# A decoder layer on eight cores: the depthwise convolution as products of 64 by 64 quarters on TensorE

## The chip, the cores and the metric

The kernel runs on the 8 cores of one Trainium2 chip. Each core does one batch element of 512 tokens by 256 features and exchanges nothing with the others. The metric is the device time of the slowest core in microseconds (us).

## The reference

One decoder layer with layer norms ahead of three parts, and each part added to its input:

```python
x = x + attn(layernorm(x))          # 16 heads of 16; causal, weights (q.k/4)**2 over their sum
x = x + gelu(h @ ctx.T) * (h @ ctx.T) @ ctx      # h = layernorm(x); ctx 512 x 256 of this batch element
x = x + ffn(layernorm(x))

def ffn(x):                                       # 256 -> 1024 -> 256
    h = bit_linear(x, w1)                         # rows rounded to 8 bits, weights to -1, 0, 1
    h = depthwise_conv1d(h, conv_w, conv_b)       # 3 taps along the 512 tokens, own weights per channel
    h = silu(h)
    return bit_linear(h, w2)                      # again scaled by each token's largest magnitude
```

The change concerns the convolution with its bias and silu, and the order of the whole program.

## The kernel before

The kernel is written engine by engine: each engine has its own list of steps, and the order in each list is written out by hand or by a search; semaphores hold the engines together. Tokens lie in four tiles of 128. The attention, the context part and the first half of the feed-forward part (`norm1_transpose` to `ffn_up`) work by tile `t`; all products but those of the quantised feed-forward weights are fp32. `scores` uses the array of TensorE in four strips of 32 rows, `sum_values` in four strips of 32 columns, so that four products run at a time; each fp32 product shows up as two records.

The hidden layer of 1024 channels lies as `NF` = 8 blocks of 128 channels on the partitions, tokens along the free dimension, in the tile `hs` with one column of padding on each side. `up_scaled` on VectorE writes it from the up product. The convolution goes by `WINDOW` `w` of about 128 tokens, in which a window ends one token ahead of its tile's end, and by pairs `i` of blocks. There are two ways for a pair. In `PE_PAIRS` stand the pairs that go through TensorE: `convolve` multiplies each block three times, shifted by one token each time, with a 128 by 128 diagonal matrix of one tap's weights (`diags`, made by GpSimd in `tap_diagonal`), and `silu_of_product` on ScalarE takes bias and silu from PSUM block by block. The other pairs go through `centre_tap` on ScalarE (centre tap and bias), `left_taps` and `right_taps` on VectorE and `silu` on ScalarE for both blocks at once. Of 16 pairs (4 windows by 4) 8 go each way; none of window 0 goes through TensorE.

Behind that come the magnitudes (`magnitudes`, ScalarE), their maximum over the channels by folding (`fold_pair`, `fold_to_one`, `max_of_last_pair`, `fold_last`, VectorE), a transpose on TensorE (`hidden_max_rows`), the maximum per token (`token_max`) and its inverse, spread again over the partitions by TensorE (`spread_hidden_scales`, `s2B_copy`); then `scale_hidden` on VectorE and `round_hidden` on ScalarE (pairs of `ROUNDED_ON_ACT`, two passes) or VectorE (one pass), the down product `ffn_down` and the last sum `finish`, whose rows SyncE stores.

`PSUM` has 8 banks; the third argument of TensorE's steps is the bank, the fourth is what must have been read out of it before. ScalarE must load another function table whenever it goes from gelu to silu or back. The functions as the profile's lines have them:

Of the kernel before, what the change touches and what calls it, by code (L numbers as in the profile page):

```python
# [5 lines left out]
def decoder_layer(nc, x, ctx_rows, ctx_cols, w_qk, w_v, w_o, w_up, conv_w, conv_b, w_down, out):  # L6
# [13 lines left out]
    L, D = x.shape  # L20
# [3 lines left out]
    HALF = L // 2  # L24
    KD = D // P
# [27 lines left out]
    PE_PAIRS = ((), (0, 2, 3), (0, 2), (0, 2, 3))  # L53
    ROUNDED_ON_ACT = [(0, 1), (0, 2), (1, 0), (1, 1), (1, 2), (1, 3), (2, 0), (2, 2), (3, 0), (3, 2)]
    DIAG_BLOCKS = sorted({2 * i + n for pairs in PE_PAIRS for i in pairs for n in range(2)})

    with ExitStack() as stack:
# [6 lines left out]
        def each(name, count=T):  # L64
# [14 lines left out]
        cb = sb("cb", [P, NF])  # L79
        wsum = sb("wsum", [P, 2])  # L80
# [51 lines left out]
        am = sb("am", [P, L])  # L132
        mx4, mq4 = sb("mx4", [P, WINDOWS, 2]), sb("mq4", [P, WINDOWS, 2])
# [45 lines left out]
            sem("centre_ready"), sem("left_ready"), sem("conv_ready"), sem("silu_ready"))  # L179
        diag_ready, conv_in_psum = sem("diag_ready"), sem("conv_in_psum")  # L180
# [38 lines left out]
        def tapped(w, f):  # L219
            return TAPPED.index((w, f)) + 1  # L220

# [21 lines left out]
        def _(sp):  # L243
# [7 lines left out]
            for s in (1, 0):  # L251
                for k in range(KD):
# [22 lines left out]
        def _(pool):  # L275
# [18 lines left out]

            def tap_diagonal(f, tap):
                if f == DIAG_BLOCKS[0] and tap == 0:
                    pool.wait_ge(conv_loaded, 32)
                    pool.wait_ge(consts_ready, 3)
# [30 lines left out]
            mask(1, 0)  # L329
            tap_diagonal(0, 0)  # L330
            mask(1, 1)
# [3 lines left out]
            tap_diagonal(1, 1)  # L335
            rstd(1, 0)
            tap_diagonal(1, 2)
            tap_diagonal(4, 0)
            tap_diagonal(4, 1)
            tap_diagonal(4, 2)  # L340
            mask(2, 0)
            mask(2, 1)
# [5 lines left out]
            tap_diagonal(6, 2)  # L348
            tap_diagonal(7, 0)
            tap_diagonal(7, 1)  # L350
            tap_diagonal(7, 2)
            mask(3, 0)
            rstd(2, 0)
            mask(3, 1)
            rstd(1, 1)
            rstd(1, 2)
# [7 lines left out]
        def _(act):  # L364
# [5 lines left out]
            def sum_weights(w):  # L370

                act.wait_ge(raw_loaded[w], 16)
# [82 lines left out]
            def centre_tap(w, f):  # L455
# [3 lines left out]
                if w == 0 and f == 0:  # L459
                    act.wait_ge(conv_loaded, 32)  # L460
# [6 lines left out]
            def silu(w, i):  # L467
                a, b = WINDOW[w]
                act.wait_ge(conv_ready, tapped(w, 2 * i + 1))
# [22 lines left out]
            def silu_of_product(w, i, bank):  # L492
# [27 lines left out]
            xn1T_copy(1, 7)  # L520
            v_copy(0, 4)
            xn1T_copy(2, 5)
            xn1T_copy(3, 6)
            square(0, 1, 0, 1)
            split_heads(1, 7)
            split_heads(2, 4)
            split_heads(3, 5)
            v_copy(1, 6)
            oT_copy(0, 7)
            k_copy(1, 4)  # L530
            square(1, 0, 1, 0)
            square(1, 1, 1, 1)
            k_copy(3, 4)
            onT_copy(0, 6)
            k_copy(2, 7)
            square(1, 0, 0, 0)
            square(1, 1, 0, 1)
            v_copy(2, 4)
            v_copy(3, 6)
            square(2, 0, 2, 0)  # L540
            square(2, 1, 2, 1)
            oT_copy(1, 7)
            xn2T_copy(0, 5)
            square(2, 0, 0, 0)
            square(2, 1, 0, 1)
            gelu(0, 0, 6)
            gelu(0, 1, 7)
            square(2, 0, 1, 0)
            square(2, 1, 1, 1)
            onT_copy(1, 5)  # L550
            square(3, 0, 3, 0)
            square(3, 1, 3, 1)
            oT_copy(2, 7)
            square(3, 0, 0, 0)
            square(3, 1, 0, 1)
            xqT_copy(0, 6)
            onT_copy(2, 7)
            square(3, 0, 1, 0)
            square(3, 1, 1, 1)
            xn2T_copy(1, 6)  # L560
            centre_tap(0, 0)
            centre_tap(0, 1)
            centre_tap(0, 2)
# [898 lines left out]
```

## Time and profile before

| | us |
|---|---|
| median of 3 runs | 96.03 (95.07 to 96.15) |
| the profiled execution, its own time | 95.81 |
| its span on the slowest core (core 1) | 94.0 |
| spans of the eight cores | 92.1 to 94.0 |
| TensorE busy | 85.8 (91%) |
| ScalarE busy | 70.6 (75%) |
| VectorE busy | 67.6 (72%) |
| GpSimd busy | 26.4 (28%) |

The span runs from the first to the last instruction of a core, and the time of an execution lies about 1.8 us above the longest span. PE is TensorE's products, PEld its weight loads, DVE is VectorE, ACT is ScalarE, POOL is GpSimd. The granted clock of TensorE was 1.00 on core 1 throughout. Products overlap in the records, so that the busy time of a group and the mean of one record are not its price in a stream; the distance from its first start to the start of the next group is.

### The profile page before, as it was taken

The page shows a single profiled execution, that of the slowest core. Times are in us where ns is not written, and L with a number is a line of the kernel's source. Part 1 is how long each engine was busy: PE and PEld are TensorE (multiplying, and loading weights), DVE is VectorE, ACT ScalarE, POOL GpSimd, SP SyncE. Part 2 cuts the span into 40 slices and gives each one's busy share as a digit, 9 for nine tenths or more (in the row PEclk, how much of TensorE's full clock was granted, in tenths as well). Part 3 has the DMA queues.
Part 4 walks back from the last instruction along what each step waited for, and adds up shares of the span by engine and source line. Part 5 has one row for each costly group of instructions (what it writes and reads, how often), then busy time and mean ns, then how long its engine had stood idle before and what let it go on. Part 6 is the DMA issues. An engine that isn't in the chain of part 4 may idle for free.

```text
span 94.0 us, 2573 instructions; the slowest of 8 cores (92.1 to 94.0 us)
## 1 busy us (share of the span) xinstructions
PE 85.8 (91%) x959; PEld 72.3 (77%) x959; DVE 67.6 (72%) x210; ACT 70.6 (75%) x161; POOL 26.4 (28%) x53
## 2 busy tenths in 40 slices
PE   4979899999999999999999999999999998956770
PEld 4949779798777787796769977878999997933350
DVE  2418306339960069997689938989999999999990
ACT  6061369748877778467799999758999999999920
POOL 6546326103998990092202000222002000000000
PEclk9999999999999999999999999999999999999999
DMA  1699999940000000000000000000000000000014
GB/s 48 142 254 205 278 315 332 313 134 0 0 0 7 0 0 7 0 3 14 0 0 0 7 0 0 7 0 0 0 0 0 7 3 0 0 0 3 0 63 167
DMA packets 4685, 5.43 MB, mean 58 GB/s; under 512 B 576, under 2 KB 4160, under 8 KB 4672
## 3 DMA queue, kind: packets, MB, share of 16 engines
q1 hardware_dynamic: 4672, 5.26, 19.4%
q8 instruction: 8, 0.13, 0.6%
q14 instruction: 5, 0.04, 0.1%
HBM read 4.73 MB, written 0.52 MB: 56 GB/s over the span
## 4 chain that ended last, share of the span: by engine, by line
PE 72%; ACT 21%; issue 2%; DVE 1%; POOL 0%; ACTq 0%; POOLq 0%
PE psum L1125 36%; PE psum L1176 11%; PE psum L1238 6%; PE psum L1193 6%; PE psum L1137 4%; PE psum L1130 3%; ACT act_out L464 3%; ACT A L422 3%; ACT hq L479 3%; ACT act_out L477 2%; PE psum L1300 2%; PE psum L1202 2%; ACT hs L490 2%; ACT act_out L470 1%; ACT L470 1%
## 5 line engine op out<-in xcount | busy, mean ns | idle before, releaser
L422 ACT ACTIVATE A<-psum 128x1024 f32<-128x1024 f32 x20 | 19.7, 1024 | 7.8 <-PE psum L1176 7.3
L280 POOL TENSOR_TENSOR rs<-ve,neg_half 128x1 f32<-128x1 f32 x12 | 6.8, 566 | 28.1 <-DVE ve L663 28.1
L292 POOL TENSOR_SCALAR_AFFINE_SELECT A<-A 128x1024 f32<-128x1024 f32 x8 | 9.5, 1189 | 15.7 <-ACT A L422 15.7
L1125 PE MATMUL psum<-hs,diags 128*128 128x128 f32 (+1 forms) x96 | 11.8, 276 | 0.4 <-issue 0.4
L1176 PE MATMUL psum<-qT,kT 32*128 32x256 f32 x160 | 11.5, 399 | 0.5 <-ACT qT L386 0.4
L1125 PEld LDWEIGHTS psum<-hs,diags 128*128 128x128 f32 x96 | 11.3, 192 | 0.6 <-issue 0.5
L1125 PE MATMUL psum<-xn1T,wqk 128*128 128x128 f32 x64 | 9.9, 318 | 0.5 <-ACT xn1T L403 0.5
L1125 PEld LDWEIGHTS psum<-xn1T,wqk 128*128 128x128 f32 x64 | 9.1, 226 | 1.4 <-ACT xn1T L403 0.9
L1176 PEld LDWEIGHTS psum<-qT,kT 32*128 32x128 f32 x160 | 7.5, 184 | 2.8 <-issue 2.0
L1193 PE MATMUL psum<-A,V 128*32 128x128 f32 x320 | 9.6, 274 | 0.0
L1193 PEld LDWEIGHTS psum<-A,V 128*32 128x32 f32 x320 | 8.5, 110 | 1.1 <-issue 1.0
L1125 PE MATMUL psum<-xn2T,ctxT 128*128 128x128 f32 x64 | 8.3, 280 | 0.2
L1238 PE MATMUL psum<-ctxR,gT 128*128 128x256 f32 x32 | 8.4, 392 | 0.0
L1125 PEld LDWEIGHTS psum<-xn2T,ctxT 128*128 128x128 f32 x64 | 7.5, 191 | 1.0 <-ACT xn2T L439 0.7
L767 DVE TENSOR_SCALAR den<-psum 128x16 f32<-128x16 f32 x4 | 0.7, 175 | 9.7 <-PE psum L1202 9.7
L738 DVE TENSOR_REDUCE wsum<-act_out 128x1 f32<-128x2048 f32 x2 | 4.6, 2282 | 4.3 <-DMA act_out<-w_up 4.3
L464 ACT ACTIVATE act_out<-hs,cb,cw 128x127 f32<-128x127 f32 (+2 forms) x16 | 6.9, 509 | 0.0
L299 POOL TENSOR_TENSOR diags<-ident,cw 128x128 f32<-128x128 f32 x18 | 6.6, 399 | 0.0
L904 DVE TENSOR_TENSOR act_out<-act_out,s2B 128x256 f32<-128x256 f32 (+2 forms) x16 | 6.4, 420 | 0.0
L1238 PEld LDWEIGHTS psum<-ctxR,gT 128*128 128x128 f32 x32 | 5.5, 190 | 1.1 <-issue 0.6
L1300 PE MATMUL psum<-w_dn_q,hq 128*128 128x256 bf16 x32 | 4.7, 274 | 1.8 <-ACT hq L479 1.4
L490 ACT ACTIVATE hs<-act_out 128x256 f32<-128x256 f32 (+2 forms) x15 | 6.0, 436 | 0.0
(104 smaller groups left out, 172.0 us busy)
## 6 DMA issues: line engine op xcount, KB each, us to landing
act_out<-w_up SPq DMA_DIRECT2D x1, 1024.0 KB, 9.9
act_out<-w_down SPq DMA_DIRECT2D x1, 1024.0 KB, 13.9
x_in<-x SPq DMA_DIRECT2D x4, 128.0 KB, 3.9
wqk_raw<-w_qk SPq DMA_DIRECT2D x4, 128.0 KB, 3.6
ctxT<-ctx_cols SPq DMA_DIRECT2D x1, 512.0 KB, 11.3
ctxR<-ctx_rows SPq DMA_DIRECT2D x1, 512.0 KB, 12.1
out<-xn SPq DMA_DIRECT2D x4, 128.0 KB, 1.9
wv<-w_v SPq DMA_DIRECT2D x1, 256.0 KB, 6.7
```

The source lines that it names most:

```text
L280: pool.tensor_tensor(rs[n][:, t:t + 1], ve[n][:, t:t + 1], neg_half[:, t:t + 1], ALU.pow).then_inc(rstd_ready[n], 1)
L292: pool.affine_select(out=own, in_=own, compare_op=ALU.is_ge, fill=0.0, base=0, pattern=[[0, SIDE], [1, P]], channel_multiplier=-1).then_in ...
L299: pool.tensor_tensor(diag(f, tap), ident[:, :], cw[:, f, tap:tap + 1].to_broadcast([P, P]), ALU.mult).then_inc(diag_ready, 1)
L422: act.activation(A[:, group(t, side) % RING, j, :], psum[:, 2 * buf:2 * buf + 2, :].rearrange("p a n -> p (a n)"), ACT.Square, scale=QSCAL ...
L464: act.activation(cv[:, f, a:b], hs[:, f, a + 1:b + 1], ACT.Identity, scale=cw[:, f, 1:2], bias=cb[:, f:f + 1]).then_inc(centre_ready, 1)
L490: act.activation(parts(w, 2 * i, 2), act_out[:, 2 * i:2 * i + 2, a:b], ACT.Abs).then_inc(abs_ready[w], 1)
L904: dve.tensor_tensor(act_out[:, 2 * i:2 * i + 2, a:b], act_out[:, 2 * i:2 * i + 2, a:b], s2B[:, a:b].unsqueeze(1).to_broadcast([P, 2, b - a ...
L1125: ins = pe.matmul(dst, lhsT, rhs, start=(n == 0), stop=(n == len(pairs) - 1))
L1176: ins = pe.matmul(psum[:, bank + r, m * 2 * P:(m + 1) * 2 * P], kT[row:row + ROWS, j, m, :], qT[row:row + ROWS, t, m, :, :].rearrange("p e ...
L1193: ins = pe.matmul(psum[32 * a:32 * a + 32, bank, g * P:(g + 1) * P], V1[:, j, GROUP * g + a, :], A[:, slot, j, at:at + P], start=(j == 0), ...
L1238: ins = pe.matmul(psum[:, bank, 0:D], gT[:, t % 2, c, :], ctxR[:, c, :], start=(c == 0), stop=(c == NC - 1))
L1300: ins = pe.matmul(psum[:, bank, 0:D], hq[:, f, t * P:(t + 1) * P], w_dn_q[:, f, :], start=(f == 0), stop=(f == NF - 1))
```

## The change

All 16 pairs go through TensorE. In `convolve` each product of a diagonal block of 128 by 128 becomes two products of 64 by 64: the upper half of the channels and the lower half. For the first block of a pair the halves stay where they are; for the second one the upper half is written to the lower partitions of PSUM and the other way round, so that the four products of a tap use four different quarters of the array. Every second block of the hidden layer lies with its halves swapped from there on; so its biases (`cb_swapped`) and its down weights are loaded swapped, in two and four loads in place of one. A block of a pair has a bank of its own. GpSimd makes the diagonals of all 8 blocks (24 in place of 18). The lists of all engines are in another order, from a short search. Steps for taps on GpSimd are added but not used (`POOL_TAPS` is empty).

```diff
-    PE_PAIRS = ((), (0, 2, 3), (0, 2), (0, 2, 3))
-    ROUNDED_ON_ACT = [(0, 1), (0, 2), (1, 0), (1, 1), (1, 2), (1, 3), (2, 0), (2, 2), (3, 0), (3, 2)]
+    PE_PAIRS = ((0, 1, 2, 3), (0, 1, 2, 3), (0, 1, 2, 3), (0, 1, 2, 3))
+    ROUNDED_ON_ACT = [(0, 0), (1, 1), (1, 2), (1, 3), (2, 0), (2, 3), (3, 0), (3, 2)]
+    SWAPPED = len(PE_PAIRS[0])
+    RAW_PARTS = (16, 64 if SWAPPED == 4 else 80)
...
-            sp.dma_start(w_raw[:, KD * F:2 * KD * F].rearrange("p (f n) -> p f n", f=NF),
-                         w_down.rearrange("(f p) n -> p f n", p=P)).then_inc(raw_loaded[1], 16)
+            down = w_raw[:, KD * F:2 * KD * F].rearrange("p (g e n) -> p g e n", e=2, n=D)
+            down_rows = w_down.rearrange("(g e h p) n -> e h p g n", e=2, h=2, p=HP)
+            for e in range(2):
+                for h in range(2):
+                    to = HP * (h ^ e)
+                    sp.dma_start(down[to:to + HP, 0:SWAPPED, e, :], down_rows[e, h, :, 0:SWAPPED, :])\
+                        .then_inc(raw_loaded[1], 16)
...
+            for to in (0, HP):
+                sp.dma_start(cb_swapped[to:to + HP, :], conv_b[HP - to:2 * HP - to, :]).then_inc(conv_loaded, 16)
...
# silu_of_product, ScalarE
-                    ins = act.activation(act_out[:, f, a:b], psum[:, bank, n * HALF:n * HALF + b - a],
-                                         ACT.Silu, bias=cb[:, f:f + 1])
+                    ins = act.activation(act_out[:, f, a:b], psum[:, bank + n, 0:b - a], ACT.Silu,
+                                         bias=(cb_swapped if n else cb)[:, f:f + 1])
...
# convolve, TensorE
-                for n in range(2):
-                    f = 2 * i + n
-                    ins = product(psum[:, bank, n * HALF:n * HALF + b - a],
-                                  [(diag(f, tap), hs[:, f, a + tap:b + tap]) for tap in range(3)])
+                for tap in range(3):
+                    for n in range(2):
+                        f = 2 * i + n
+                        for r in (0, HP):
+                            to = HP - r if n else r
+                            ins = pe.matmul(psum[to:to + HP, bank + n, 0:b - a], diag(f, tap)[r:r + HP, r:r + HP],
+                                            hs[r:r + HP, f, a + tap:b + tap], start=(tap == 0), stop=(tap == 2))
```

The new lists from the first convolution on (arguments cut to tile or window and part; TensorE, then the ends of ScalarE's and VectorE's):

```
TensorE: ... sum_values(3) xqT_transpose(0) context_down(1,1) o_rows(3) ffn_up(0,0) ffn_up(0,1) context_up(2,0)
  onT_transpose(3) context_up(2,1) wo_product(3) convolve(0,0) (0,1) (0,2) (0,3) norm2_transpose(3) xqT_transpose(1)
  context_down(2,0) ffn_up(1,0) ffn_up(1,1) context_up(3,0) context_up(3,1) context_down(2,1) context_down(3,0)
  context_down(3,1) hidden_max_rows(0) convolve(1,0) (1,1) (1,2) (1,3) xqT_transpose(2) spread_hidden_scales(0)
  ffn_up(2,0) ffn_up(2,1) xqT_transpose(3) convolve(2,0) (2,1) (2,2) ffn_up(3,0) hidden_max_rows(1) ffn_up(3,1)
  convolve(2,3) (3,0) (3,1) spread_hidden_scales(1) convolve(3,2) hidden_max_rows(2) convolve(3,3) ffn_down(0,0)
  spread_hidden_scales(2) ffn_down(0,1) hidden_max_rows(3) ffn_down(0,2) spread_hidden_scales(3) ffn_down(0,3) ...
ScalarE, around window 0: ... gelu(2,1) silu_of_product(0,0) magnitudes(0,0) silu_of_product(0,1) (0,2)
  magnitudes(0,1) silu_of_product(0,3) xqT_copy(1) xn2T_copy(3) magnitudes(0,2) (0,3) gelu(3,0) gelu(3,1)
  silu_of_product(1,0) ...
VectorE, early: ... split_heads(1) sum_weights(0) weight_mean(0) round_weights(0) clip_weights(0,1) split_heads(2)
  sum_weights(1) denominator(0) ...
VectorE, end: ... s2B_copy(1) scale_hidden(1,0) scale_hidden(1,1) fold_pair(3,1) token_max(2) round_hidden(1,0)
  fold_pair(3,2) token_clip(2) fold_to_one(3) token_inverse(2) max_of_last_pair(3) token_undo(2) fold_last(3)
  scale_hidden(1,2) scale_hidden(1,3) token_max(3) scale_hidden(2,0) token_clip(3) scale_hidden(2,1) token_inverse(3)
  scale_hidden(2,2) (2,3) round_hidden(2,1) (2,2) scale_hidden(3,0) token_undo(3) scale_hidden(3,1) (3,2)
  round_hidden(3,1) scale_hidden(3,3) finish(0) round_hidden(3,3) finish(1) finish(2) finish(3)
```

## Rows read from the trace of the kernel before

**Rows 1.** The page: engine totals, TensorE and transfers in 40 slices (tenths busy).
```profile
PE 85.8 (91%) x959; PEld 72.3 (77%) x959; DVE 67.6 (72%) x210; ACT 70.6 (75%) x161; POOL 26.4 (28%) x53
...
PE   4979899999999999999999999999999998956770
...
DMA  1699999940000000000000000000000000000014
```
**Rows 2.** Waits of TensorE, the longest: us in total, times, longest one.
```profile
PE psum L1300 <- ACT hq L479: 1.4, 3, 0.5
```
**Rows 3.** Timeline of TensorE, windows 1 and 2: start, us, line, count.
```profile
71.59 1.06 PE L1125 MATMUL psum<-xqT,w_up_q 128*128 128x128 bf16 x16
72.48 2.90 PE L1125 MATMUL psum<-hs,diags 128*128 128x128 f32 x24
75.22 0.28 PE L1250 MATMUL psum<-identb,xq 128*128 128x128 bf16 x2
```
**Rows 4.** Timeline of TensorE behind the last convolution, and of VectorE in the tail.
```profile
82.85 0.38 PE L1281 MATMUL psum<-ident,am 128*128 128x128 f32 x2
...
84.25 0.43 DVE L866 TENSOR_REDUCE hs<-act_out 128x129 f32<-128x258 f32 x1
...
87.01 1.09 DVE L904 TENSOR_TENSOR act_out<-act_out,s2B 128x256 f32<-128x256 f32 x3
...
89.78 1.88 DVE L919 SCALAR_TENSOR_TENSOR xn<-psum,sdq,x 128x256 f32<-128x256 f32 x4
```
**Rows 5.** Timeline of TensorE at value sums (L1193) and scores (L1176).
```profile
17.66 1.08 PE L1193 MATMUL psum<-A,V 128*32 128x128 f32 x32
18.67 1.16 PE L1125 MATMUL psum<-xn1T,wqk 128*128 128x128 f32 x8
...
37.80 1.15 PE L1176 MATMUL psum<-qT,kT 32*128 32x256 f32 x16
38.88 2.83 PE L1193 MATMUL psum<-A,V 128*32 128x128 f32 x96
41.69 1.15 PE L1176 MATMUL psum<-qT,kT 32*128 32x256 f32 x16
```
**Rows 6.** Groups of instructions: count, busy us, mean ns of one, idle before.
```profile
L464 ACT ACTIVATE act_out<-hs,cb,cw 128x127 f32<-128x127 f32 (+2 forms) x16 | 6.9, 509 | 0.0
L501 ACT ACTIVATE act_out<-psum,cb 128x128 f32<-128x128 f32 (+1 forms) x16 | 5.1, 379 | 0.2 <-PE psum L1125 0.2
L841 DVE SCALAR_TENSOR_TENSOR act_out<-hs,cw,act_out 128x127 f32<-128x127 f32 (+2 forms) x16 | 5.0, 346 | 0.0
L848 DVE SCALAR_TENSOR_TENSOR act_out<-hs,cw,act_out 128x127 f32<-128x127 f32 (+2 forms) x16 | 4.9, 345 | 0.0
L470 ACT ACTIVATE act_out<-act_out 128x254 f32<-128x254 f32 (+2 forms) x8 | 3.3, 427 | 0.0
L299 POOL TENSOR_TENSOR diags<-ident,cw 128x128 f32<-128x128 f32 x18 | 6.6, 399 | 0.0
```
**Rows 7.** Timeline of TensorE around the second norm of tiles 2 and 3.
```profile
56.55 1.03 PE L1238 MATMUL psum<-ctxR,gT 128*128 128x256 f32 x4
57.41 0.75 PE L1130 MATMUL psum<-ident,xn 128*128 128x128 f32 x4
58.27 1.16 PE L1125 MATMUL psum<-xn2T,ctxT 128*128 128x128 f32 x8
```
**Rows 8.** The chain that ended last, where ScalarE goes from gelu to silu.
```profile
53.81 1.28 ACT L470
...
55.10 0.41 ACT act_out L470
```
**Rows 9.** Groups of instructions by form, between the rounded rows and the hidden layer.
```profile
L832 DVE TENSOR_TENSOR hs<-psum,sB 128x512 f32<-128x512 f32 x8 | 5.3, 685 | 0.1
...
L451 ACT ACTIVATE xqT<-psum 128x256 bf16<-128x256 bf16 x4 | 1.6, 390 | 0.0
```
**Rows 10.** Timeline of VectorE at the second sum of weights.
```profile
23.48 2.28 DVE L738 TENSOR_REDUCE wsum<-act_out 128x1 f32<-128x2048 f32 x1
```

More of the change, by code:

```diff
@@ L24, in decoder_layer @@
     HALF = L // 2
+    HP = 64
     KD = D // P
@@ L220, in tapped, with on_vector @@
             return TAPPED.index((w, f)) + 1
+        def on_vector(w, f):
+            return [k for k in TAPPED if (k[0], k[1] // 2) not in POOL_TAPS].index((w, f)) + 1
         def convolved(w, i):
@@ L610, in _ @@
-            silu_of_product(1, 3, 5)
-            quantised_rows(3)
-            magnitudes(1, 3)
-            centre_tap(2, 6)
-            centre_tap(2, 7)
-            xqT_copy(3, 7)
-            silu_of_product(2, 0, 3)
-            silu(2, 1)
-            silu_of_product(2, 2, 0)
+            gelu(3, 0, 7)
+            gelu(3, 1, 4)
+            silu_of_product(1, 0, 6)
+            magnitudes(1, 0)
+            silu_of_product(1, 1, 2)
+            quantised_rows(2)
+            magnitudes(1, 1)
@@ L953, in _ @@
             norm(1, 0)
[L954 to L960 removed]
+            add_attention(1, 5)
+            stats(1, 1)
+            moments(1, 1)
+            variance(1, 1)
+            norm(1, 1)
             round_weights(1)
             clip_weights(1, 1)
[L963 removed]
+            denominator(2, 7)
+            invert_denominator(2)
+            divide(2, 7)
             clip_weights(1, 2)
+            gate(0, 0, 4)
+            gate(0, 1, 6)
+            gate(1, 0, 7)
+            gate(1, 1, 4)
+            add_attention(2, 6)
+            stats(1, 2)
+            moments(1, 2)
+            variance(1, 2)
+            add_mix(0, 5)
+            norm(1, 2)
             stats(2, 0)
@@ L1003, in _ @@
             divide(3, 0)
-            add_mix(1, 7)
+            up_scaled(0, 0, 1)
+            up_scaled(0, 1, 2)
+            gate(2, 0, 3)
+            variance(2, 1)
+            centre3(1)
+            row_max(1)
+            gate(2, 1, 6)
+            row_clip(1)
+            add_attention(3, 5)
+            row_inverse(1)
+            stats(1, 3)
+            row_undo(1)
+            moments(1, 3)
+            row_scale(1, 1)
+            variance(1, 3)
+            round_rows(1)
+            norm(1, 3)
@@ new lines, in _ @@
+            row_clip(2)
+            token_max(0, 1)
+            row_inverse(2)
+            stats(2, 3)
+            row_scale(2, 1)
+            moments(2, 3)
+            round_rows(2)
+            variance(2, 3)
+            token_clip(0)
+            centre3(3)
+            row_undo(2)
+            row_max(3)
+            token_inverse(0)
+            row_clip(3)
+            token_undo(0)
+            row_inverse(3)
+            fold_pair(1, 1)
+            row_scale(3, 1)
+            row_undo(3)
@@ L1119, in free @@
             def free(after):
-                if after:
-                    pe.wait_ge(*after)
+                for semaphore, value in after:
+                    pe.wait_ge(semaphore, value)
             def product(dst, pairs):
@@ L1131, in transpose_row, with keep_warm @@
                 return ins
-            def keep_warm(products, bank, after=None, operand=identb):
+            def keep_warm(products, bank, after=(), operand=identb):
                 free(after)
```

605 lines of the change are left out of this document (283 added, 322 removed).

## The prediction

> **What bounds the kernel now.** I read the engines' shares and their slices first [rows 1]: TensorE is busy 91% of a 94.0 us span, and from its fourth slice to the 35th it stands at 8 or 9 tenths. Busy is not proof, so I went to its waits [rows 2]: the longest sum, 1.4 us, belongs to the down product in the tail. Then I measured TensorE's stream by starts: what a group costs is the distance to the start of the next group. A pair of blocks of the convolution, 6 fp32 products seen as 12 records, costs 1.37 us (two pairs in 75.22 - 72.48 = 2.74 us) [rows 3], 114 ns a record and no gap. So from about 11 us to the end of the last convolution at 82.85 us the kernel goes as fast as TensorE's program goes. After that VectorE is the bound: from the maximum of the last pair of blocks (84.25) to the end of the four finishing sums (89.78 + 1.88 = 91.66) its operations follow one another nearly without a hole [rows 4]. So the time is: the last convolution's end T = 82.85, then 8.8 us to VectorE's end, then 94.0 - 91.66 = 2.3 us for the last store. The profiled execution took 95.81 us for its span of 94.0; the median of the runs is 96.03. I add my sum to the median.
>
> **The products of quarters.** 8 pairs on TensorE become 16. Before, 8 x 1.37 = 11.0 us. Afterwards a pair is 3 taps x 2 blocks x 2 halves = 12 products, 24 records, of a quarter of the array each, and four in a row use four different quarters. No quarter is in the trace, but two other tilings are. The value sums use four strips of 32 columns with 128 moving columns, as the convolution has: 32 records cost 18.67 - 17.66 = 1.01 us, 96 cost 41.69 - 38.88 = 2.81 [rows 5]. The slope is 1.80 / 64 = 28.1 ns a record, a quarter of the 114 ns of the whole array, and 0.11 us is fixed for a run of them. At that price a pair is 24 x 28.1 = 0.67 us, 16 pairs 10.8 us, and the order in the diff makes six uninterrupted runs (windows 0 and 1 whole; three pairs; three pairs; one; one), 0.7 us: 11.5 us, +0.5. The scores, four strips of 32 rows, cost 38.88 - 37.80 = 1.08 us for 16 records of 256 columns, 33.8 ns per 128 columns [rows 5]: 24 x 33.8 x 16 = 13.0, with the runs 13.7, +2.7. Downwards, four abreast without any fixed part is 10.8, -0.2. I take +0.5, as the value sums have the same 128 columns and the price of a record is the whole array's by four. So twice the convolution is bought for about the same TensorE time, and the engine that bounds the kernel is not relieved.
>
> **What is taken off ScalarE and VectorE.** 16 centre taps (6.9 us) and 8 silus of pairs (3.3) go, 16 silus of single blocks (5.1) come: ScalarE -5.1 us. 16 left and 16 right taps go: VectorE -9.9 us [rows 6]. The new order hands some of ScalarE's copies and roundings to VectorE, so that both end up lighter, by less. All of it lies beside TensorE's stream. What a lighter engine can give back there is what TensorE loses in short holes: the four transposes of the second norm at 57.41 take 0.86 us to the next start, where four records at the 114 ns of the convolution would take 0.46 [rows 3, 7]. I count some 2 us of such holes between 11 and 83 us, and credit 1.2.
>
> **What the order costs.** Window 0 had no product before; now four pairs stand in a row, and the ones of window 1 too, so that two chains lose their cover. First: ScalarE's switch from gelu to silu now starts behind the first product of window 0. In the trace it takes 1.28 us and the silu follows 0.01 us later [rows 8]. Then four pairs of silus at 2 x 0.32 us [rows 6] and two magnitudes (passes over 254 columns, as the silu of 0.41 [rows 8]) stand ahead of the copy, 0.39 [rows 9], that the up product of tile 1 waits for: 1.28 + 2.56 + 0.82 + 0.39 = 5.0 us. TensorE has three more pairs (2.0), two rows of transposes (0.5) and one half of a down mix (57.41 - 56.55 = 0.86 [rows 7]) ahead of that product, 3.4 us. That is a hole of up to 1.6 us; as the load may begin while ScalarE still waits for the product, I take the middle, 0.8. The Trainium skill, "ScalarE: Activation LUTs", section "What ACT_TABLE_LOAD costs", adds a drain to the load and has about 2.66 us for a switch; the row here shows 1.28 and no drain, and by the page the hole would be 1.4 us longer and the sum 98.4.
>
> Second: behind window 1's last product the chain to window 2's first runs nearly bare: transposes (0.3), ScalarE's copy (0.39 [rows 9]), half an up product ((72.48 - 71.59) / 2 = 0.45 [rows 3]), VectorE's scaling of it (0.685 [rows 9]) and four handovers, with other work ahead in both queues: 2.3 to 3 us. TensorE has some 1.5 us of its own in it, the up product among it; the earlier order had two pairs of products there (2.74 us [rows 3]). 1.0 taken. The two holes together: 0.5 to 3, taken 1.8.
>
> **The early edits, costed at nothing.** Six more diagonals on GpSimd are 6 x 0.37 = 2.2 us [rows 6], beside an engine busy 28% of the span; ahead of two masks and the second norm's root they would cost what they delay. The down weights come in four loads of 64 partitions and the biases in two more; all loads had landed by the ninth slice, about 21 us [rows 1], and VectorE came to the sum of the down weights at 23.48 [rows 10]; what the new order puts ahead of it and takes away there is about as long. That sum now stands ahead of tile 0's denominator: a load later by more than 2 us would hold tile 0's and 1's attention on VectorE's queue, and TensorE has about 3 us to cover it (a call of scores at 1.08, a value product, rows of transposes). Below nothing neither can go, since neither takes work off TensorE.
>
> **The tail.** One more product of the maximum's rows comes ahead of the last convolution (two transposes, +0.2 on T). Ahead of the maximum of the last pair VectorE has, from the spread of window 1 on, one copy, two scalings (three take 1.09 us, 0.34 from start to start [rows 4]), two folds, a maximum, a rounding and small steps, 2.7 us at 0.34 for a wide one; TensorE has 1.8 us from there to T (two pairs, two transposes): the maximum of the last pair starts at T + 0.9, where it was T + 1.4. Behind it VectorE's list is the old one plus one scaling (0.34) less one small inverse: 7.4 + 0.2 us. So T + 8.5 in place of T + 8.8: -0.3.
>
> **Sum.** +0.5 (quarters) + 0.2 (rows of the maximum) + 1.8 (holes of the order) - 1.2 (holes that close) - 0.3 (tail) = +1.0 us. Predicted: 96.03 + 1.0 = 97.0 us, about 1% slower, which a measurement of this kernel (some 2%) can't tell from no change.
>
> **Rivals.**
> 1. *The quarters don't go four abreast.* The upper and the lower rows of the array write halves of the same PSUM bank here, and nothing in the trace does that: the scores' four row strips write four different banks, and the value sums use all rows. If such products take turns, two go at a time: 24 records x 56 ns = 1.35 us a pair, 21.6 us for 16, +10.6 against 11.0. TensorE being the bound from 11 us on, some 9 of it show: 105 us. This is the slower side; it decides as soon as a run of a pair takes over about 0.9 us. The page "TensorEngine Tiling (Array Packing)" of the Trainium skill, section "Restrictions and Gotchas", speaks for it: different row tiles, it says, cannot access the same PSUM bank simultaneously. No run so far shows whether partitions apart are exempt; the two halves here never share a partition, and this is why I give it little.
> 2. *The relief reaches TensorE.* All of the 2 us of holes closes, the new order makes none: T = 82.85 + 0.7 - 2.0 = 81.5, end 0.3 earlier still: -1.6, 94.4 us, and down to 93.4 if the tail's operations too find VectorE ahead. For it: VectorE loses 9.9 us. Against it: the tail's list on VectorE is no shorter, and TensorE's waits before 83 us are small.
> 3. *The order leaves larger holes.* Both chains above at their long end: +0.5 + 0.2 + 3 - 1.2 - 0.3 = +2.2; with a third hole of the same kind at window 3, or quarters at the scores' price, up to 2 more: 98.2 to 100.4 us. For it: window 0 comes later in the new order, so that its chain meets those of the other windows. Against it: both engines of the chains are lighter.
>
> **How the numbers follow.** Forecast 0.55 (95.5 to 98.0), rival 1 0.08, rival 2 0.2, rival 3 0.17. The range of 8 in 10 leaves out rival 1 and the ends of the other two: 94.2 to 99.6. Faster by over 2% (under 94.1) only by the better half of rival 2: 0.11. Slower by over 2% (over 97.95): rivals 1 and 3 and the forecast's upper edge, 0.3. The rest, 0.59, is within 2%.
>
> **What would show it.** Pairs of window 0 with 24 records in 0.65 to 0.70 us from start to start say four abreast; 1.3 us says rival 1. TensorE holes of about 1 us ahead of the up product of tile 1 and of window 2's first product show the order's price; the last convolution should end at 83.5 to 85. From the maximum of the last pair to the last finishing sum 7.6 us, VectorE full. If instead the last convolution ends before 82 us, my holes were wrong; if VectorE has holes in the tail, the tail's bound was.

## The result

The changed kernel took 97.04 us (median of 19 runs, 96.16 to 98.17), the kernel before 96.22 beside it (19 runs, 95.07 to 98.19): a ratio of 1.0111 with a 95% interval of 1.0074 to 1.0148. The forecast was 97.0 us, 1% slower.

The page of the kernel after, its slowest core: engine totals, and TensorE and transfers in 40 slices, beside [rows 1].
```profile
PE 84.2 (89%) x1247; PEld 69.8 (74%) x1247; DVE 64.5 (68%) x189; ACT 61.6 (65%) x138; POOL 30.7 (32%) x59
...
PE   4956799999699999999999999999999699975780
...
DMA  1489998993000000000000000000000000000024
```
ScalarE lost 9.0 us (70.6 to 61.6), VectorE 3.1 (67.6 to 64.5), and TensorE carries twice the convolution in 1.6 us less busy time. None of it shows in the time. Two things are to be seen in the slices: the transfers last into the tenth slice where they ended in the ninth, and TensorE has a notch in its eleventh.

To see where time went, the same four stages were read from every core of each profile: **A** from the first scores to window 0's first product, **B** from there to the start of the last product of the last convolution (0.1 us ahead of the prediction's T), **C** from there to the maximum of the last pair, **D** from there to the end of the last finishing sum. B, C and D agree between cores within 0.05 us as long as the granted clock holds, so each stands as the median of such cores; where no core's clock held to the end (the two kernels with the centre tap alone), B and C are the median and D is the shortest. Before has no product in window 0, so A and B are one there.

| kernel | A, by core | B | C | D |
|---|---|---|---|---|
| before | A + B: 71.45 to 71.47 on seven cores, 72.34 on one | | 1.52 | 7.40 |
| after | 48.93 to 49.10 on five, 49.37, 50.07, 50.20 | 23.18 | 1.12 | 7.67 |
| second blocks uncrossed | 48.92 to 50.99 | 33.01 | 0.98 | 7.69 |
| whole products | 48.91 to 50.38 | 32.26 | 0.97 | 7.70 |
| one load for the down weights | 48.93 on seven, 49.01 | 23.18 | 1.12 | 7.67 |
| centre tap alone | 48.93 to 50.46 | 22.09 | 1.92 | 8.02 |
| two windows unscaled | 48.93 to 50.85 | 23.18 | 1.12 | 7.37 |
| both of these | 48.97 to 50.96 | 21.38 | 1.77 | 7.34 |

On a core without a loss in A the change is +0.66 up to the last product (48.93 + 23.18 against 71.45) and -0.13 behind it (8.79 against 8.92), +0.5 in all. The measured difference is larger, 0.8 us between the medians and 1.1 by the ratio. In A three cores of the changed kernel lose 0.4 to 1.3 us, the slowest among them, and one core of the kernel before loses 0.9. That the rest of the difference lies there is likely and not shown, as the time that a core takes to its first scores (9.3 to 11.4 us in the two profiles) counts too.

TensorE from window 0's products to the last convolution, kernel after, core 0: start, us, line, count, idle time before and what ended it. These answer to [rows 3, 7].
```profile
60.68 2.84 PE L1296 MATMUL psum<-hs,diags 64*64 64x127 f32 x96
63.45 0.44 PE L1150 MATMUL psum<-ident,xn 128*128 128x128 f32 x2
63.72 0.28 PE L1270 MATMUL psum<-identb,xq 128*128 128x128 bf16 x2
...
63.95 1.03 PE L1258 MATMUL psum<-ctxR,gT 128*128 128x256 f32 x4
65.04 1.07 PE L1145 MATMUL psum<-xqT,w_up_q 128*128 128x128 bf16 x16
...
70.58 2.85 PE L1296 MATMUL psum<-hs,diags 64*64 64x128 f32 x96
73.48 0.28 PE L1270 MATMUL psum<-identb,xq 128*128 128x128 bf16 x2
...
73.72 0.27 PE L1311 MATMUL psum<-ident,sc 128*128 128x128 f32 x1
74.74 1.07 PE L1145 MATMUL psum<-xqT,w_up_q 128*128 128x128 bf16 x16 [0.76 <-ACT sB L502]
...
75.76 0.28 PE L1271 MATMUL psum<-ident,sdq 128*128 128x128 f32 x1
76.19 2.20 PE L1296 MATMUL psum<-hs,diags 64*64 64x128 f32 x72 [0.16 <-issue]
78.33 0.62 PE L1145 MATMUL psum<-xqT,w_up_q 128*128 128x128 bf16 x8
...
82.05 0.89 PE L1296 MATMUL psum<-hs,diags 64*64 64x129 f32 x24
82.87 0.44 PE L1304 MATMUL psum<-ident,am 128*128 128x128 f32 x2
```
Four pairs of quarters take 63.45 - 60.68 = 2.77 us and one alone 82.87 - 82.05 = 0.82: 27 ns a record (1.95 us for 72), 0.17 us for a run, 0.69 us a pair. The rival that the quarters don't go four abreast is out.

ScalarE of the same core at the switch to silu, beside [rows 8].
```profile
60.32 1.28 ACT L553 ACT_TABLE_LOAD   x1
61.63 0.37 ACT L553 ACTIVATE act_out<-psum,cb 128x127 f32<-128x127 f32 x1
...
64.40 0.42 ACT L500 ACTIVATE xqT<-psum 128x256 bf16<-128x256 bf16 x1
```
The load stands behind the first product in the program, yet starts 0.36 us ahead of it (60.32 against 60.68): ScalarE loads while it waits for the product. The silu follows 0.03 us behind the load's end, and 0.95 us behind the start of window 0's first product. Window 1 has the same 0.95 us (70.58 to 71.53), and there the load had ended 1.86 us before the silu. So the load of window 0 cost nothing, and all eight cores show this.

VectorE of the same core in the tail, beside [rows 4].
```profile
84.97 0.41 DVE L891 TENSOR_REDUCE hs<-act_out 128x129 f32<-128x258 f32 x1
...
91.72 0.92 DVE L944 SCALAR_TENSOR_TENSOR xn<-psum,sdq,x 128x256 f32<-128x256 f32 x2 [0.30 <-PE psum L1323]
```

### The profile page after: what moved, and what is told of

Read it like the earlier page. It is cut to its first block, busy times and chain, and to the rows that moved or that the text cites. A ratio compares the mean times of both kernels' runs of the same rounds, so it can differ in the third digit from the quotient of the medians.

```text
span 94.8 us, 3140 instructions; the slowest of 8 cores (93.2 to 94.8 us)
## 1 busy us (share of the span) xinstructions
PE 84.2 (89%) x1247; PEld 69.8 (74%) x1247; DVE 64.5 (68%) x189; ACT 61.6 (65%) x138; POOL 30.7 (32%) x59
## 3 DMA queue, kind: packets, MB, share of 16 engines
q1 hardware_dynamic: 4880, 5.26, 21.2%
## 4 chain that ended last, share of the span: by engine, by line
PE 62%; ACT 12%; DVE 10%; issue 6%; DMA 4%; POOL 1%; SPq 1%; DVEq 0%; ACTq 0%; POOLq 0%
PE psum L1145 25%; PE psum L1196 12%; PE psum L1213 10%; PE psum L1258 6%; DMA wqk_raw<-w_qk 4%; ACT act_out L553 4%; PE psum L1150 3%; DVE hs L881 3%; ACT hq L531 2%; PE psum L1323 2%; PE psum L1222 2%; DVE act_out L929 2%; ACT act_out L529 2%; DVE hs L857 1%; ACT L553 1%
## 5 line engine op out<-in xcount | busy, mean ns | idle before, releaser
L313 POOL TENSOR_SCALAR_AFFINE_SELECT A<-A 128x1024 f32<-128x1024 f32 x8 | 10.5, 1328 | 6.5 <-ACT A L471 6.4
L1296 PE MATMUL psum<-hs,diags 64*64 64x128 f32 (+2 forms) x384 | 11.9, 271 | 0.2 <-issue 0.2
L1296 PEld LDWEIGHTS psum<-hs,diags 64*64 64x64 f32 x384 | 10.5, 132 | 1.4 <-issue 1.3
L342 POOL TENSOR_TENSOR diags<-ident,cw 128x128 f32<-128x128 f32 x24 | 9.8, 441 | 3.7 <-DMA cb_swapped<-conv_b 3.7
L1145 PE MATMUL psum<-xn1T,wqk 128*128 128x128 f32 x64 | 8.4, 280 | 1.8 <-POOL wqk L307 1.8
L1145 PEld LDWEIGHTS psum<-xn1T,wqk 128*128 128x128 f32 x64 | 7.8, 191 | 2.5 <-ACT xn1T L452 1.5
L1258 PE MATMUL psum<-ctxR,gT 128*128 128x256 f32 x32 | 7.7, 379 | 0.0
L553 ACT ACTIVATE act_out<-psum,cb 128x128 f32<-128x128 f32 (+2 forms) x16 | 5.9, 367 | 2.4 <-PE psum L1296 2.4
L479 ACT ACTIVATE oT<-psum 128x512 f32<-128x512 f32 x4 | 2.4, 599 | 7.2 <-PE psum L1213 7.2
L857 DVE TENSOR_TENSOR hs<-psum,sB 128x512 f32<-128x512 f32 x8 | 5.3, 684 | 1.2 <-PE psum L1145 1.2
```

Of the source, the lines that this page charges most:

```text
L313: pool.affine_select(out=own, in_=own, compare_op=ALU.is_ge, fill=0.0, base=0, pattern=[[0, SIDE], [1, P]], channel_multiplier=-1).then_in ...
L342: pool.tensor_tensor(diag(f, tap), ident[:, :], cw[:, f, tap:tap + 1].to_broadcast([P, P]), ALU.mult).then_inc(diag_ready, 1)
L553: ins = act.activation(act_out[:, f, a:b], psum[:, bank + n, 0:b - a], ACT.Silu, bias=(cb_swapped if n else cb)[:, f:f + 1])
L1145: ins = pe.matmul(dst, lhsT, rhs, start=(n == 0), stop=(n == len(pairs) - 1))
L1258: ins = pe.matmul(psum[:, bank, 0:D], gT[:, t % 2, c, :], ctxR[:, c, :], start=(c == 0), stop=(c == NC - 1))
L1296: ins = pe.matmul(psum[to:to + HP, bank + n, 0:b - a], diag(f, tap)[r:r + HP, r:r + HP], hs[r:r + HP, f, a + tap:b + tap], start=(tap == 0 ...
```

## Experiments

Theory: up to T the changed kernel goes as fast as TensorE's program, which four quarters abreast leave as long as it was; relief of the other engines buys nothing. Rival: VectorE's list is the bound, or bounds it together with TensorE.

**1. Second blocks uncrossed.** Each pair then uses two quarters in place of four; its biases and down weights go uncrossed too.
```diff
-                            to = HP - r if n else r
-                            ins = pe.matmul(psum[to:to + HP, bank + n, 0:b - a], diag(f, tap)[r:r + HP, r:r + HP],
+                            ins = pe.matmul(psum[r:r + HP, bank + n, 0:b - a], diag(f, tap)[r:r + HP, r:r + HP],
```


> The changed kernel, but the second block of a pair keeps its halves where they are, so that the four products of a tap use only two quarters of the array (biases and down weights are loaded plain). Theory (four abreast only because four different quarters are used): a pair takes 1.3 to 1.35 us from start to start instead of 0.67, 16 pairs 10 to 11 us more, of which the holes of the order (about 1.5 us) swallow some: 104.5 to 107.5 us. Rival (the crossing is beside the point, products of 64 rows stream at 28 ns a record anyway): 0.67 us a pair and 97 us.

Measured 107.10 us, ratio 1.1074 (1.0930 to 1.1217). TensorE, core 0, window 0's four pairs:
```profile
61.12 5.42 PE L1290 MATMUL psum<-hs,diags 64*64 64x127 f32 x96
66.47 0.44 PE L1145 MATMUL psum<-ident,xn 128*128 128x128 f32 x2
```
5.35 us for four pairs, 1.34 each; B is 9.8 us longer. What the crossing buys is the second factor of two, and TensorE's price (0.65 us more for each of 16 pairs, 10.4) shows in the time nearly in full.

**2. Whole 128 by 128 products in the new order,** without the crossing.
```diff
-                        for r in (0, HP):
-                            to = HP - r if n else r
-                            ins = pe.matmul(psum[to:to + HP, bank + n, 0:b - a], diag(f, tap)[r:r + HP, r:r + HP],
-                                            hs[r:r + HP, f, a + tap:b + tap], start=(tap == 0), stop=(tap == 2))
+                        ins = pe.matmul(psum[:, bank + n, 0:b - a], diag(f, tap), hs[:, f, a + tap:b + tap],
+                                        start=(tap == 0), stop=(tap == 2))
```


> The changed kernel with whole diagonal blocks of 128 by 128 in place of quarters, halves not swapped. Theory (TensorE is the bound and a quarter of four is worth half a whole product): a pair takes 1.34 to 1.37 us, the 16 pairs 21.5 to 22 us, and the time is within 1 us of the uncrossed quarters: 104.5 to 107.5 us. Rival (the new order has so much room on TensorE that the products' price matters little): under 101 us.

Measured 107.33 us, ratio 1.1098 (1.0963 to 1.1233); B 9.1 us longer. The same pair costs the same in 12 whole records as in 24 uncrossed quarters:
```profile
59.52 5.52 PE L1289 MATMUL psum<-hs,diags 128*128 128x127 f32 x48
64.88 0.38 PE L1145 MATMUL psum<-ident,xn 128*128 128x128 f32 x2
```

**3. The kernel before without its left and right taps.**
```diff
-                act.wait_ge(conv_ready, tapped(w, 2 * i + 1))
+                act.wait_ge(centre_ready, tapped(w, 2 * i + 1))
...
-            left_taps(0, 0)
-            right_taps(0, 0)
```


> The kernel before, with the left and right taps on VectorE left out: the 8 pairs that don't go through TensorE get their centre tap alone. This takes 32 operations, 9.9 us, off VectorE and nothing off TensorE. Theory (TensorE is the bound from 11 us to the last convolution, VectorE only behind it): at most 0.5 us less than before, 95.7 to 96.3 us, the last convolution ending within 0.5 us of where it did relative to the first scores (71.5 us). Rival (VectorE was a bound beside TensorE in the second half): 2 to 5 us less.

Measured 96.15 us, ratio 1.0009 (0.9937 to 1.0081). A + B goes from 71.46 to 71.38 on the median core, C and D stay at 1.52 and 7.40. In the kernel before 9.9 us of VectorE's work cost nothing: what the change takes from VectorE was free already.

**4. Centre tap alone in the products.**
```diff
-                for tap in range(3):
+                for tap in (1,):
```


> The changed kernel with the centre tap alone on TensorE: 4 products a pair in place of 12, everything else as it is. This takes 16 x 0.45 = 7 us off TensorE and nothing off the other engines. Theory (TensorE alone is the bound in the changed kernel up to the last convolution): 4 to 6 us less than the changed kernel, 91 to 93 us. Rival (the new order's chains through ScalarE and VectorE are what bounds its second half): less than 2 us, 95 to 97 us.

A miss: 97.50 us where before took 96.58 beside it. Of some 7 us taken from TensorE, B gave back 1.09 (23.18 to 22.09). TensorE of this kernel, core 0:
```profile
59.61 1.13 PE L1296 MATMUL psum<-hs,diags 64*64 64x127 f32 x32
62.22 0.44 PE L1150 MATMUL psum<-ident,xn 128*128 128x128 f32 x2 [1.48 <-DVE xn L694]
...
71.97 0.27 PE L1270 MATMUL psum<-identb,xq 128*128 128x128 bf16 x2 [0.91 <-ACT xq L536]
...
73.23 1.07 PE L1145 MATMUL psum<-xqT,w_up_q 128*128 128x128 bf16 x16 [0.57 <-ACT sB L502]
```
The time became holes, ended by VectorE's normed rows and by ScalarE's rounded ones: right behind TensorE's program stand the chains of the other two. Of the 1.09 us C took 0.80 back, alike on all eight cores, and on core 0 while the clock still stood at 1.00 (until 85 us). So the last pair's maximum starts only 0.3 us sooner after the first product (B + C, 24.01 against 24.30). D got longer by 0.35 us or more, as TensorE's clock fell there. Busy time by stretch, same core; the number behind POOL is the granted clock:
```profile
60.00:82.00 22.00, 16.77 (x223) 12.21 (x215) 19.26 (x71) 19.70 (x60) 1.82 (x3) 1.00 0.00 1
82.00:86.00 4.00, 1.82 (x10) 0.81 (x10) 4.00 (x17) 3.15 (x10) 0.00 (x0) 0.89 0.02 4
86.00:92.00 6.00, 6.00 (x30) 3.87 (x28) 4.36 (x16) 3.42 (x10) 0.00 (x0) 0.51 0.13 44
```
From 86 us on the clock is at its lower level, 1.2 GHz, behind a stretch in which TensorE mostly waited. All eight cores of this profile show it in the tail, and none of the changed kernel's profile.

**5 to 8. Work moved off VectorE, and a hole closed by order.** First two scalings of window 1, which stand behind the maximum of the last pair, go to GpSimd; then the four of window 0; then hole 2 is closed by order (the rounded rows and their transposes drawn ahead of window 1's last products); then all three.
```diff
+            def scale_hidden(w, i):
+                a, b = WINDOW[w]
+                pool.wait_ge(s2B_ready[w], 1)
+                pool.tensor_tensor(act_out[:, 2 * i:2 * i + 2, a:b], act_out[:, 2 * i:2 * i + 2, a:b],
+                                   s2B[:, a:b].unsqueeze(1).to_broadcast([P, 2, b - a]),
+                                   ALU.mult).then_inc(pool_scaled, 1)
...
+            scale_hidden(1, 2)
+            scale_hidden(1, 3)
```


> The changed kernel with two of the scalings of window 1, which VectorE does behind the maximum of the last pair, handed to GpSimd, idle there. This takes 2 x 0.34 = 0.68 us off VectorE's tail. Theory (VectorE's list bounds the tail, 7.67 us in the changed kernel): the tail takes 7.0 us, the time 0.5 to 0.7 us less than the changed kernel's, a ratio to the kernel before of 1.003 to 1.007 in place of 1.011. Rival 1 (ScalarE's roundings, full too from there on, bound it): no change. Rival 2 (GpSimd's passes slow VectorE's): no change or longer.

Measured 98.24 us, ratio 1.0243 (1.0201 to 1.0284): slower than the change itself. VectorE, then GpSimd, core 0:
```profile
80.59 1.31 DVE L945 TENSOR_TENSOR act_out<-act_out,s2B 128x256 f32<-128x256 f32 x2
81.82 0.95 DVE L897 TENSOR_TENSOR hs<-hs 128x258 f32<-128x258 f32 x1
```
```profile
80.64 1.85 POOL L348 TENSOR_TENSOR act_out<-act_out,s2B 128x256 f32<-128x256 f32 x2 [9.41 <-DVE s2B L759]
```
Beside GpSimd's two passes VectorE's two scalings take 1.31 us, where three took 1.09 [rows 4], and the fold 0.95 where the changed kernel's took 0.43. So C goes from 1.12 to 2.11, more than the 0.34 that D loses (7.67 to 7.33) on the two cores whose clock held. On the other six the granted clock fell in the tail, and D is 8.02 to 9.06: part of the loss is the clock's. The Trainium skill, "SBUF — State Buffer", section "SBUF: two separate sides", says that VectorE and GpSimd share a pair of ports that one of them holds for a whole instruction; the lengthened passes agree with it.

```diff
+    POOL_SCALED = [(0, 0), (0, 1), (0, 2), (0, 3)]
```


> The changed kernel with the four scalings of window 0 handed to GpSimd: 4 x 0.34 = 1.36 us off VectorE between 75 and 78 us, ahead of the last convolution. New theory (from 66 us on VectorE's list and TensorE's stream are both full and meet at the maximum of the last pair, within 0.1 us; so one of them relieved alone gives little, as the centre tap alone showed for TensorE): 0 to 0.5 us less than the changed kernel, ratio 1.006 to 1.011. Rival 1 (VectorE is the only bound there): 1.0 to 1.4 us less, ratio 0.997 to 1.001. Rival 2 (GpSimd's passes slow VectorE's): no change or longer.

Measured 97.35 us, ratio 1.0083 (1.0039 to 1.0128). B, C and D are the changed kernel's to 0.01 us (23.18, 1.12, 7.67): no stage moved, and the ratio is not told apart from 1.0111.

```diff
+            xqT_transpose(2, 6, ((silu_ready, 5),))
             convolve(1, 3, 0, ((xn2T_ready[3], 1), (token_max_ready, 1)))
-            xqT_transpose(2, 6, ((silu_ready, 5),))
```


> The changed kernel with the hole of TensorE ahead of the up product of tile 2 (0.9 us) closed by order alone: the rounded rows of tile 2 go ahead on ScalarE, their transposes ahead of window 1's last pair on TensorE, the scaling of that up product ahead of window 0's on VectorE. Theory (the hole is what the order costs, on the path): 0.4 to 0.8 us less than the changed kernel, ratio 1.003 to 1.007. New theory's edge (VectorE full from 66 us on, so that only what it starts earlier counts): 0.2 to 0.5 us less. Rival (another wait takes its place at once): no change.

Measured 97.22 us, ratio 1.0144 (1.0105 to 1.0182). TensorE, core 3:
```profile
68.60 2.20 PE L1296 MATMUL psum<-hs,diags 64*64 64x128 f32 x72
71.07 0.27 PE L1270 MATMUL psum<-identb,xq 128*128 128x128 bf16 x2 [0.27 <-ACT xq L536]
...
73.83 0.28 PE L1270 MATMUL psum<-identb,xq 128*128 128x128 bf16 x2 [0.41 <-ACT xq L536]
...
74.22 2.20 PE L1296 MATMUL psum<-hs,diags 64*64 64x128 f32 x72
```
From window 1's first product to window 2's it takes 74.22 - 68.60 = 5.62 us, where the changed kernel took 76.19 - 70.58 = 5.61. The hole ahead of the up product is gone and two smaller ones stand ahead of the transposes, for ScalarE's rounded rows. That the chain through ScalarE sets this distance, whatever TensorE does in between, is argued from these rows: VectorE's scaling of the up product, which window 2 needs as well, ends at nearly the same time. Behind it 0.3 us is lost, so that B is 23.50.

```diff
+    POOL_SCALED = [(0, 0), (0, 1), (0, 2), (0, 3), (1, 2), (1, 3)]
```


> The three edits together (six scalings on GpSimd, the hole closed). New theory (two lists meet at the maximum of the last pair; both relieved, the sum is more than the single gains): 1.3 to 2.2 us less than the changed kernel, ratio 0.988 to 0.998, that is, faster than the kernel before. Rival (single gains add up or less): under 1 us less, ratio over 1.0.

Measured 99.07 us, ratio 1.0353 (1.0311 to 1.0394), B 23.51, C 2.16: the losses of the parts, and no gain from their sum. Here the clock fell in the tail of seven cores (D 7.96 to 8.75, against 7.33 on the eighth). GpSimd's help spoils the test, so the next ones leave work out instead.

**9 and 10. The scalings of windows 0 and 1 left out,** first of the changed kernel, then of the one with the centre tap alone.
```diff
-            scale_hidden(0, 0)
-            scale_hidden(0, 1)
...
-            scale_hidden(1, 3)
```


> The changed kernel without the eight scalings of the hidden layer of windows 0 and 1 (they are left out, nothing takes them over): VectorE loses 6 x 0.34 = 2.0 us before the last convolution ends and 2 x 0.34 behind the maximum of the last pair. In the changed kernel window 0's first product to the end of the last convolution takes 23.18 us on every core. If VectorE's list alone bounds that stretch, it falls by 1 us or more; if TensorE alone or both together do, it stays within 0.2 us of 23.18. The tail (maximum of the last pair to the last finishing sum, 7.67) falls by 0.3 to 0.7 us if VectorE bounds it, and stays if ScalarE's roundings do. Time 0 to 0.9 us below the changed kernel.

Measured 96.33 us, ratio 1.0038 (0.9995 to 1.0080). B is 23.18 still, on every core: 2 us less on VectorE bring nothing up to T. D falls by 0.30.

```diff
-                for tap in range(3):
+                for tap in (1,):
```


> The centre tap alone in the products (4 of 12 left, the side taps left out) and the eight scalings of windows 0 and 1 left out as well: TensorE loses 7 us, VectorE 2.7. With the centre tap alone the stretch from window 0's first product to the end of the last convolution took 22.09 us on every core, 1.1 less than with all taps. If TensorE and VectorE bind together there, both relieved bring more than the sum of each alone: 21.2 us or less. If ScalarE's list or the order of the chains binds (each pair of silus and a magnitude 0.82 us on ScalarE), it stays at 21.7 to 22.1.

Measured 96.44 us, ratio 1.0032 (0.9998 to 1.0067), B 21.38. Off B come 0 us for VectorE's scalings, 1.1 for TensorE's products and 1.8 for both, and off B + C, up to the maximum of the last pair, 0, 0.3 and 1.15: more than the sum, as two engines that bind one behind the other give, though short of the 21.2 that was asked for, and little of the some 9 us taken out. The two holes ahead of the transposes, ended by VectorE's normed rows and by ScalarE's rounded rows, are as long as with the scalings in; core 5:
```profile
63.27 0.44 PE L1145 MATMUL psum<-ident,xn 128*128 128x128 f32 x2 [1.48 <-DVE xn L697]
...
73.03 0.28 PE L1265 MATMUL psum<-identb,xq 128*128 128x128 bf16 x2 [0.91 <-ACT xq L539]
```

**11. Besides the scalings, ScalarE's roundings in one pass.**
```diff
-                act.activation(pair, pair, ACT.Copy, bias=MAGIC).then_inc(hidden_rounded, 1)
-                act.wait_ge(hidden_rounded, ROUNDED_ON_ACT.index((w, i)) + 1)
-                act.activation(hq[:, 2 * i:2 * i + 2, a:b], pair, ACT.Copy,
-                               bias=-MAGIC).then_inc(hq_ready[1], 1)
+                act.activation(hq[:, 2 * i:2 * i + 2, a:b], pair, ACT.Copy).then_inc(hq_ready[1], 1)
```


> The changed kernel with the eight scalings of windows 0 and 1 left out and, besides, ScalarE's roundings of the hidden layer made one copy each in place of an addition and a subtraction of the rounding constant (the rounding itself is left out): ScalarE loses 0.42 us for each of eight pairs, seven of them in the tail. If VectorE alone bounds the tail, it is as long as with the scalings alone left out (7.0 to 7.4 us from the maximum of the last pair to the last finishing sum); if ScalarE's roundings share the bound, it falls to 6.5 us or less.

Measured 96.38 us, ratio 0.9985 (0.9935 to 1.0034). D falls to 7.26 from 7.37: with some 2.9 us off ScalarE's list in the tail, 0.11. The tail is mostly VectorE's. That two scalings less (0.68) brought only 0.30 is a new wait: VectorE now stands still for the rows of the maximum from TensorE (0.58 us in the kernel of experiment 9, 0.53 here, core 3).
```profile
83.58 0.28 DVE L900 TENSOR_TENSOR am<-hs 128x129 f32<-128x129 f32 x1
84.40 0.42 DVE L905 TENSOR_REDUCE mx<-psum 128x2 f32<-128x256 f32 x1 [0.53 <-PE psum L1296]
```

**12. One load for the down weights.** What is left to explain is A. The kernel after, core 0: TensorE, then VectorE at the sum of the down weights, beside [rows 10].
```profile
22.54 1.28 PE L1213 MATMUL psum<-A,V 128*32 128x128 f32 x34
24.68 1.07 PE L1213 MATMUL psum<-A,V 128*32 128x128 f32 x30 [0.87 <-issue]
```
```profile
24.06 2.29 DVE L763 TENSOR_REDUCE wsum<-act_out 128x1 f32<-128x2048 f32 x1 [0.94 <-DMA act_out<-w_down]
```
A value product stops in its middle, between two records that wait for no semaphore, and VectorE waits 0.94 us for the down weights.
```diff
-            for e in range(2):
-                for h in range(2):
-                    to = HP * (h ^ e)
-                    sp.dma_start(down[to:to + HP, 0:SWAPPED, e, :], down_rows[e, h, :, 0:SWAPPED, :])\
-                        .then_inc(raw_loaded[1], 16)
+            sp.dma_start(w_raw[:, KD * F:2 * KD * F].rearrange("p (f n) -> p f n", f=NF),
+                         w_down.rearrange("(f p) n -> p f n", p=P)).then_inc(raw_loaded[1], 16)
...
-            for to in (0, HP):
-                sp.dma_start(cb_swapped[to:to + HP, :], conv_b[HP - to:2 * HP - to, :]).then_inc(conv_loaded, 16)
```


> The changed kernel with the down weights in the one load of the kernel before and without the two small loads of the swapped biases: the second blocks' down weights and biases are left uncrossed, all else is the changed kernel. Open is why some cores of the changed kernel lose 0.4 to 1.3 us on TensorE between the first scores and window 0's first product (48.93 us on five cores, 49.4 to 50.2 on three), most of it in one hole at 24 us inside a value product with no waiting semaphore. Theory: the four loads of 64 partitions stretch the loading from about 21 us to about 23.5 us, and the fetch of TensorE's next instructions, which falls at about 20 to 23 us, queues behind them; with the one load the transfers end at about 21 us again, at least six of eight cores show 48.9 to 49.1 us, and the time goes to 0.2 to 0.9 us above the kernel before (ratio 1.002 to 1.009). Rival: TensorE's longer program makes the holes; then they stay on about half of the cores and the ratio stays at about 1.011.

Measured 96.72 us, ratio 1.0079 (1.0033 to 1.0125). The transfers end in the ninth slice again, and the same value product runs through; the page, then TensorE of core 0:
```profile
DMA  1999999950000000000000000000000000000024
```
```profile
21.56 2.03 PE L1202 MATMUL psum<-A,V 128*32 128x128 f32 x64
23.52 1.15 PE L1185 MATMUL psum<-qT,kT 32*128 32x256 f32 x16
```
A is 48.93 us on seven cores and 49.01 on the eighth, with TensorE's program as long as ever (1247 records). So the split loads, of down weights and biases together, make the hole in the value product, and the longer program alone does not.

The traces also show what ends the hole. In the eleven kernels with split loads 42 of 88 cores have one of 0.2 to 2.0 us, at the same place of the program. Each ends 1.2 to 1.6 us after the first transfer of the instruction queue has ended (on core 0 it ends at 23.17 us, and TensorE goes on at 24.68). That transfer ends 8.8 to 13.7 us after the first scores with the split loads (median 11.8), and 8.4 to 11.6 with the one load (median 10.3). So the traces bear out that the gap is a late fetch of instructions; that the fetch is late because it queues behind the loads is argued, and not shown.

Not every loss in A is this hole. Of the three in the changed kernel's profile, cores 0 (1.24 us) and 6 (0.41) have it. Core 4 loses its 1.14 us earlier, at a product that waits for the weights of V, which land at 11.90 us:
```profile
11.99 1.10 PE L1145 MATMUL psum<-wv,xn1T 128*128 128x256 f32 x4 [1.14 <-issue]
```
The core of the kernel before that loses 0.9 us waits at the same product, so this loss needs no split load.

In the time the gain of 0.3 us is smaller than the two intervals, and in the profile of this kernel the clock fell in the tail of four cores (D 7.99 to 8.28).

No kernel tried beats the one before while it does the whole work. The version that the runs point to, with crossed second blocks in fewer or later loads, wasn't tried.

## Why the prediction was right, and where its steps were not

The time came out as forecast, though by steps of which several missed:

- **Four abreast at a quarter of the price:** right. The six runs took 2.77, 2.90, 2.14, 2.13 and twice about 0.82, 11.6 us against 11.0: +0.6 for +0.5. The row strips' price (+2.7) was too dear, because two column halves and two row halves overlap as fully as four column strips do. "TensorEngine Tiling (Array Packing)" of the Trainium skill, "Restrictions and Gotchas", has it that row tiles cannot access the same PSUM bank simultaneously; here the upper and the lower rows write halves of one bank that share no partition, and 0.69 us a pair against 1.34 uncrossed shows no turn-taking. By the measurement the sentence does not hold for halves on different partitions.
- **ScalarE and VectorE lighter, beside TensorE's stream:** right for VectorE. Experiments 3, 6 and 9 show it from both kernels: 9.9, 1.4 and 2 us off VectorE move the way to T by less than 0.1. No run takes work off ScalarE alone ahead of T.
- **Hole 1, 0.8 us:** mis-sized. It is 65.04 - 63.95 - 0.86 = 0.23 us. The lower end of its range was right: the load began while ScalarE still waited, and cost nothing. Without its 1.28 us the prediction's own sums, 5.0 against 3.4, leave 0.3. By the Trainium skill, "ScalarE: Activation LUTs", "What ACT_TABLE_LOAD costs", a drain would have made it larger; the rows show the silu 0.03 us behind the load and no drain.
- **Hole 2, 1.0 us:** about right, with 0.9 us ahead of the up product and 0.3 ahead of window 2's first pair. The up product waits for ScalarE's copy, as forecast; experiment 7, which closes this hole, leaves the distance to window 2's products as it was, with TensorE waiting for ScalarE's rounded rows, which the forecast did not have.
- **Holes that close, 1.2 of 2 us:** more closed. With +0.6, +0.2 for the rows of the maximum, +0.23 and +1.2, A + B of +0.66 leaves 1.6 us, by subtraction. Of these the four transposes of the second norm are 0.4: they now take 0.22 and 0.27 us in two places for 0.86 [rows 7]. Where the rest closed stays open.
- **The early edits, costed at nothing:** wrong. The last load's transfers end at 23.7 us on the page's core against 21.3 before, and at 22.6 against 21.4 on the median core; two cores lose 0.4 and 1.2 us in the value product. The text looked for the cost on VectorE's queue, and it came on TensorE, in a gap that ends behind the instruction queue's transfer.
- **The tail, -0.3:** -0.13. C fell by 0.40 for the 0.5 forecast, D grew by 0.27 for 0.2. That the tail is mostly VectorE's list, experiments 9 and 11 show.
- **"As fast as TensorE's program goes":** true only at the margin. More work on TensorE shows nearly in full (experiments 1 and 2), but of 7 us less B gives back 1.1, and B + C 0.3 (experiment 4). So rival 2, relief that reaches TensorE, had little room, and neither TensorE nor VectorE, relieved alone, has more than about 1 us up to T.

In sum, +1.3 us forecast to T became +0.66 on a core without a loss in A, and some of what was missing came back as losses in A on the slowest cores. So the total was right partly by luck, because two errors offset each other.

## What to carry to other kernels

A move that makes an engine cheaper buys only what that engine holds back, so before taking work off the bound engine, ask which chain stands right behind it; leaving the work out on the chip tells in one run. Crossing halves so that four quarters work at once halves the price of small products, but layouts made by splitting a load have their price in the loading stage. And a gap of TensorE in which nothing is waited for is to be looked up in the transfers, those of the instruction queue among them.

## What the runs showed of the hardware

- **GpSimd passes over a wide tile slow VectorE's:** 0.34 to 0.65 us for a scaling and 0.43 to 0.95 for a fold in experiment 5.
- **TensorE's clock fell in the tail** on all cores of experiment 4, where TensorE had mostly waited just before: 0.51 of full speed from 86 to 92 us, with D 0.35 to 1.5 us longer. In the tail of the changed kernel's profile no core fell; with one load for the down weights and the same tail, four of eight did and four did not. What decides it stays open.
- **A table load runs while ScalarE waits for the data** of the instruction it is for: 1.28 us, of which the program paid nothing.
- **A gap of TensorE in which it waits for nothing can be a late fetch of instructions:** in experiment 12's comparison 42 of 88 cores with split loads have gaps of 0.2 to 2.0 us, each ending 1.2 to 1.6 us after a transfer of the instruction queue, and none of eight with the one load.
